# Cross-attention and a ternary feed-forward layer: the weights turned by DMA transposes instead of TensorE, and the loops written out

## What was changed

The sign step's output is now turned by two DMA transposes per chunk, issued by SyncE behind the loads of the same step: one of 128 rows by 1024 columns (gate and value weights) to `w_up`, one of 128 by 512 (output weights) to `w_down`. TensorE's `turn_w` and ScalarE's `place_w_up` and `place_w_down` are gone, with the waits on them. The sign step waits for both transposes of the chunk before, and TensorE waits for all 32 ahead of stage two. All hardware loops are replaced by written-out steps on every engine.

```diff
-def steps(eng, first, last, step):
-    with eng.Fori(first // 2, last // 2) as turn:
-        for half in range(2):
-            step(Tile(turn, half))
...
+            def turn_w(t):
+
+                chunk = t.n - WCHUNKS
+                sp.wait_ge(tern_ready, chunk + 1)
+                up = w_up[:, :, :, :].rearrange("p m k n -> p (m k) n")
+                sp.dma_start_transpose(up[:, :, chunk * P:(chunk + 1) * P],
+                                       tern[:, 0:2, :].rearrange("p m n -> p (m n)")).then_inc(w_turned, 16)
+                sp.dma_start_transpose(w_down[:, chunk, :].rearrange("p (r n) -> p r n", n=P), tern[:, 2, :]).then_inc(w_turned, 16)
+
             def second_pass(t):
                 loads(t, t.n + 2 - WCHUNKS, tern_ready, t.n + 1 - WCHUNKS)
+                turn_w(t)
...
             def signs(t):
                 chunk = t.n - WCHUNKS
                 act.wait_ge(w_rounded, chunk + 1)
-                wait(act, w_turned, chunk * 2)
+                wait(act, w_turned, chunk * 32)
                 act.activation(tern[:], w_in[:, t.half, :, :], ACT.Sign, bias=-ROUND).then_inc(tern_ready, 1)
...
             def second_pass(t):
                 exps(t, 0)
-                place_w_up(t)
-                place_w_down(t)
                 high_o(t.ahead(-1))
                 exps(t, 1)
...
-            straight(0, 4, first_pass)
-            steps(pe, 4, 16, first_pass)
+            straight(0, 16, step)
             straight(16, 17, lambda t: step(t, spread_totals, totals_read))
-            straight(17, 18, second_pass)
-            steps(pe, 18, 28, second_pass)
-            straight(28, 32, second_pass)
+            straight(17, 32, step)
...
-            pe.wait_ge(w_up_placed, WCHUNKS)
-            pe.wait_ge(w_down_placed, WCHUNKS)
+            pe.wait_ge(w_turned, WCHUNKS * 32)
```

More of the change, by code:

```diff
@@ L169, in build @@
         w_used, tot_ready, tot_spread, gamma_step, gamma_ready = (sem(n) for n in ("w_used", "tot_ready", "tot_spread", "gamma_step", "gamma_ready"))
-        w_rounded, tern_ready, w_turned, w_up_placed, w_down_placed = (sem(n) for n in ("w_rounded", "tern_ready", "w_turned", "w_up_placed", "w_down_placed"))
+        w_rounded, tern_ready, w_turned = sem("w_rounded"), sem("tern_ready"), sem("w_turned")
         means_ready, step_x_ready, step_h_ready = sem("means_ready"), sem("step_x_ready"), sem("step_h_ready")
@@ L244, in _ @@
             straight(0, 2, first_pass)
-            steps(sp, 2, 14, first_pass)
+            straight(2, 14, first_pass)
             straight(14, 16, between)
-            steps(sp, 16, 26, second_pass)
+            straight(16, 26, second_pass)
             straight(26, 32, second_pass)
@@ L255, in store @@
                 sp.dma_start(y[bass.ds(t.n, 1)].rearrange("t p n -> p t n"), y_out[:, t.half:t.half + 1, :]).then_inc(stored[t.half], 16)
-            steps(sp, 0, TILES, store)
+            straight(0, TILES, store)
             for s in stored:
@@ L304, in _ @@
             straight(0, 2, step)
-            steps(pool, 2, 20, step)
+            straight(2, 20, step)
             straight(20, 33, step)
@@ L349, in _ @@
                 straight(0, 1, lambda t: gated(t, c))
-            straight(0, 2, step2)
-            steps(pool, 2, 28, step2)
-            straight(28, 32, step2)
+            straight(0, 32, step2)
         @block.scalar
@@ L448, in _ @@
                 act.activation(wcH[:, hd, :], (O, Y)[hd % 2][:], ACT.Copy).then_inc(wch_ready, 1)
-            straight(0, 4, first_pass)
-            steps(act, 4, 16, first_pass)
-            straight(16, 17, between)
-            straight(17, 18, second_pass)
-            steps(act, 18, 30, second_pass)
-            straight(30, 32, second_pass)
+            straight(0, 16, first_pass)
+            straight(16, 32, second_pass)
             def square(t):
@@ L513, in _ @@
             straight(31, 32, high_o)
-            straight(32, 33, place_w_up)
-            straight(32, 33, place_w_down)
             act.wait_ge(q_turned, TILES)
@@ L527, in _ @@
             act.wait_ge(means_ready, 2)
-            straight(0, 2, step2)
-            steps(act, 2, 28, step2)
-            straight(28, 32, step2)
+            straight(0, 32, step2)
         @block.tensor
@@ L612, in project @@
                         last.then_inc(wc_done, 1)
[L614 to L630, removed]
             def spread_totals(t):
@@ L656, in totals_read @@
                 pe.wait_ge(gamma_step, 1)
[L658 to L666, removed]
             pe.wait_ge(ident_made, 2)
@@ L740, in _ @@
             straight(30, 31, lambda t: project(t, (0, 1, 2, 3)))
-            straight(32, 33, turn_w)
             pe.wait_ge(o_scaled, TILES)
@@ L751, in _ @@
             pe.wait_ge(x_done, TILES)
-            straight(0, 2, step2)
-            steps(pe, 2, 28, step2)
-            straight(28, 32, step2)
+            straight(0, 32, step2)
         @block.vector
@@ L873, in _ @@
                 low_wc(hd)
-            straight(0, 4, first_pass)
-            steps(dve, 4, 16, first_pass)
+            straight(0, 16, first_pass)
             straight(16, 17, lambda t: step(t, weights_totals, weights_scales, round_w))
             straight(17, 18, second_pass)
-            steps(dve, 18, 28, second_pass)
+            straight(18, 28, second_pass)
             straight(28, 31, second_pass)
@@ L1008, in _ @@
                 straight(2, 3, stage)
-            straight(0, 2, step2)
-            steps(dve, 2, 28, step2)
-            straight(28, 32, step2)
+            straight(0, 32, step2)
 _INS = ['x', 'ctx_512', 'L0_xattn_Wc', 'L0_xattn_bc', 'L0_ffn_gate_w', 'L0_ffn_gate_b', 'L0_ffn_val_w', 'L0_ffn_val_b',
```

## The computation

```python
def bit_linear(x, w, b):
    gamma_x = clip(max(abs(x), axis=-1, keepdims=True), 1e-05, None)
    scale_x = 127.0 / gamma_x
    x_dq = clip(round(x * scale_x), -128.0, 127.0) / scale_x
    gamma_w = clip(mean(abs(w)), 1e-05, None)
    w_dq = clip(round(w / gamma_w), -1.0, 1.0) * gamma_w
    return einsum('bsd,hd->bsh', x_dq, w_dq) + b

scores = einsum('bghsd,bgtd->bghst', heads(layernorm(x)), groups(ctx)) / sqrt(32)
out = einsum('bghst,bgtd->bghsd', softmax(scores), groups(ctx))
x = x + merge(out) @ Wc.T + bc                       # Wc 512x512
n = layernorm(x)
gate = silu(bit_linear(n, gate_w, gate_b))           # gate_w, val_w 2048x512
val = bit_linear(n, val_w, val_b)
x = x + bit_linear(gate * val, out_w, out_b)         # out_w 512x2048
```

## Where the time went without the edit

| what | value |
|---|---|
| median of three runs | 710.76 us |
| the profiled execution's own time | 716.2 us |
| its span in the profile | 714.4 us |
| TensorE (PE) busy | 671.0 us, 94% |
| VectorE (DVE) busy | 590.4 us, 83% |
| ScalarE (ACT) busy | 458.0 us, 64% |
| GpSimd (POOL) busy | 418.0 us, 59% |
| mean granted TensorE clock | 0.986 |

### Its profile

The page is one execution under the profiler, slowest core; times in us unless marked ns, Lnnn a source line. Parts: engine busy times, 40 slices in busy tenths (PEclk is TensorE's granted clock), DMA queues, the critical chain, the costliest instruction groups (busy, mean ns, idle before and its releaser), DMA issues. The chain is left out here.

```text
span 714.4 us, 15849 instructions
## 1 busy us (share of the span) xinstructions
PE 671.0 (94%) x4848; PEld 377.2 (53%) x4882; DVE 590.4 (83%) x1178; ACT 458.0 (64%) x730; POOL 418.0 (59%) x427
## 2 busy tenths in 40 slices
PE   4889999999999999958999999999999999999996
PEld 3556666665666656534545454545454545454452
DVE  3478888888888888746899999999999999999983
ACT  2366665565666666652768686868686767677663
POOL 3244555444444444123777777777777777777773
PEclk9999999999999999988899999999999999999999
DMA  7234544443443433130000000000000000000000
GB/s 245 79 100 145 162 141 132 132 150 116 134 132 132 132 118 113 50 118 0 16 17 29 15 29 15 29 15 29 19 25 29 15 29 15 29 15 29 16 31 29
DMA packets 45673, 50.14 MB, mean 70 GB/s; under 512 B 3664, under 2 KB 28240, under 8 KB 45392
## 3 DMA queue, kind: packets, MB, share of 16 engines
q1 hardware_dynamic: 44832, 48.25, 21.1%
q10 hardware_dynamic: 816, 1.57, 0.6%
HBM read 41.42 MB, written 8.39 MB: 70 GB/s over the span
## 5 line engine op out<-in xcount | busy, mean ns | idle before, releaser
L326 POOL TENSOR_TENSOR h<-PT,w_in 128x512 f32<-128x512 f32 x128 | 167.1, 1316 | 51.8 <-ACT PT L483 51.6
L488 ACT ACTIVATE h<-h,quant_h 128x1024 f32<-128x1024 f32 x64 | 70.1, 1141 | 104.1 <-DVE quant_h L948 104.1
L297 POOL TENSOR_TENSOR oL<-h,oH 128x512 fp32r<-128x512 f32 x32 | 43.2, 1349 | 157.5 <-ACT oH L381 157.5
L710 PE MATMUL ST<-w_up,v_side 128*128 128x512 bf16 x511 | 132.2, 381 | 0.1
L710 PE MATMUL S<-w_up,v_side 128*128 128x512 bf16 x480 | 125.5, 381 | 5.5 <-DVE PT L923 3.5
L375 ACT ACTIVATE PT<-ST 128x1024 f32<-128x1024 f32 x64 | 65.7, 1027 | 90.8 <-PE ST L576 90.4
L727 PE MATMUL Y<-w_down,hT 128*128 128x512 bf16 x511 | 116.1, 380 | 0.2 <-ACT hT L495 0.2
L932 DVE TENSOR_REDUCE peak_c<-h 128x1 f32<-128x512 f32 x128 | 87.0, 680 | 24.4 <-POOL h L326 24.4
L332 POOL TENSOR_SCALAR w_in<-h 128x1024 bf16<-128x1024 f32 x64 | 66.6, 1047 | 54.2 <-ACT h L488 54.2
L923 DVE SCALAR_TENSOR_TENSOR PT<-S,step_x,b_up 128x512 f32<-128x512 f32 x128 | 95.5, 746 | 2.1 <-PE S L710 0.7
L926 DVE SCALAR_TENSOR_TENSOR w_in<-ST,step_x,b_up 128x512 f32<-128x512 f32 x128 | 95.1, 743 | 1.2 <-PE ST L710 0.5
(11 more groups left out here) (99 smaller groups left out, 1177.6 us busy)
## 6 DMA issues: line engine op xcount, KB each, us to landing
h<-in_x SPq DMA_DIRECT2D x32, 256.0 KB, 2.7
w_in<-in_L_ffn_gate_w SPq DMA_DIRECT2D x32, 256.0 KB, 2.9
w_in<-in_L_ffn_val_w SPq DMA_DIRECT2D x32, 256.0 KB, 3.3
w_in<-in_L_ffn_out_w SPq DMA_DIRECT2D x32, 256.0 KB, 3.7
out<-y_out SPq DMA_DIRECT2D x32, 256.0 KB, 2.0
k_side<-in_ctx SPq DMA_DIRECT2D x32, 64.0 KB, 2.4
v_side<-in_ctx SPq DMA_DIRECT2D x32, 64.0 KB, 2.8
X<-in_L_xattn_Wc ACTq DMA_DIRECT2D x1, 1024.0 KB, 6.4
```

What stands on the lines that cost most here:

```text
L326: pool.tensor_tensor(h[t.half][:, c, :], gate[:, c, :], val[:, c, :], ALU.mult).then_inc(h_ready, 1)
L488: act.activation(half_h, half_h, ACT.Identity, bias=ROUND, scale=quant_h[:, t.half:t.half + 1]).then_inc(hr_ready, 1)
L710: last = pe.matmul(B[c % 2], xqT[:, t.half, k * P:(k + 1) * P], w_up[:, part, k, c * 512:(c + 1) * 512], start=(k == 0), stop=(k == KD - 1))
```

## Forecast, written ahead of the run

The prediction took a 10.4 us ring of sign step, queue and DMA transposes to bound attention tiles 16 to 31: 16 us more, less 2 us for feed-forward loops and tail, giving 724 us, range 692 to 790.

## On the chip

Change in run time: +0.49%.

| kernel | median, us | runs | ratio to the kernel before | 95% interval |
|---|---|---|---|---|
| before | 711.59 | 20 | | |
| after | 716.12 | 20 | 1.0049 | 1.0029 to 1.0068 |

The kernel became half a per cent slower. The profiled execution of before took 716.2 us, 4.6 us above this median; TensorE's granted clock was lower in stretches of it (0.85, against 1.00 in the kernel after, from 326 to 345 us), so the two spans are not compared here. The pitches of the tiles are: the time from one tile to the next.

What follows compares the result with a forecast made beforehand.

Steps and rivals of the forecast that it cites:

- taking transposes from TensorE offers 1.1 us a tile: Attention tiles 16 to 31: without TensorE's twelve transposes and ScalarE's two copies, 1.1 us a tile, about 17 us, on offer.
- the ring of sign step, queue and transposes: Attention tiles 16 to 31: sign step, load and transpose issues, and landing repeat every 10.4 us, above the present 9.36 us.
- 1.0 us a tile, 16 us in all: Attention tiles 16 to 31: the ring holds up ScalarE's exponentials, so each tile loses 1.0 us, 16 us more.
- 6.3 us of landing: In the ring: transposes at three quarters of the loads' rate land 6.3 us after the last load is issued.
- another 1 us: In the ring: two more issues, for the DMA transposes, about 1 us.
- a short ring: Attention tiles 16 to 31: transposes land within 4 us, ring under 8.3 us, kernel about 693 us; chance of faster 0.37.
- the full 17 us: Gain over 16 attention tiles at 1.1 us each if the ring does not hold them up, about 693 us.
- the feed-forward stage changes little: Feed-forward stage: TensorE busy nine tenths throughout, only its loops change; with the shorter tail, 2 us gained.
- The 2 us given to loops and tail: Feed-forward stage's written-out loops and the shorter tail: together 2 us less.

## Afterwards

### Why the prediction had the direction and not the cause

The measured loss has one main cause: the second pass, the tiles that also prepare the weights, came to be set by a cycle of VectorE and TensorE, and that cycle grew longer, because GpSimd's product now ran into VectorE's scale-and-round step and stretched it from 1.28 to 2.08 us. A tile took 10.00 us instead of about 9.45. With plain copies in place of the DMA transposes the kernel took 716.18 us, the 716.12 us of the change itself; with GpSimd's product made to wait for the step as well it took 707.24 us, at 9.20 us a tile. The collision was removed only in that kernel with plain copies, not beside the DMA transposes; the two have the same time, pitch and step.

**The sum.** With nothing but the loops written out the kernel took 709.83 us, so moving the transposes cost 6.3 us. Here VectorE's scaling of the attention output marks the tiles; in order, the marks of tiles 16, 28 and 31 in the kernel after, then in the one with loops alone:

```profile
166.88 0.68 DVE L744 TENSOR_TENSOR h<-O,h 128x512 f32<-128x512 f32 x1
...
286.88 0.68 DVE L744 TENSOR_TENSOR h<-O,h 128x512 f32<-128x512 f32 x1
...
309.78 0.69 DVE L744 TENSOR_TENSOR h<-O,h 128x512 f32<-128x512 f32 x1
```

```profile
166.72 0.68 DVE L802 TENSOR_TENSOR h<-O,h 128x512 f32<-128x512 f32 x1
...
277.89 0.68 DVE L802 TENSOR_TENSOR h<-O,h 128x512 f32<-128x512 f32 x1
...
303.28 0.69 DVE L802 TENSOR_TENSOR h<-O,h 128x512 f32<-128x512 f32 x1
```

Twelve tiles take 120.00 instead of 111.17 us, 8.8 more. The last three, with no later tile to normalize ahead, take 22.90 instead of 25.39 us, 2.5 less. That leaves 6.3 us, the whole difference; against the kernel before, written-out loops give back about 1.5 us of it.

**That taking transposes from TensorE offers 1.1 us a tile** was the first false step. It is true that TensorE set the old pitch: with loops alone it hardly waits in the second pass and a tile takes 9.26 us, against 8.22 us without weights. But the cycle of VectorE and TensorE, which the first pass had without its scale-and-round step, was just beneath: 9.20 us when the step takes 1.27. So not 1.1 us but 0.06 us a tile could be won. The prediction set the pitch of a pass without that step as the floor of one that has it.

**That the ring of sign step, queue and transposes would set the new pitch at 10.4 us** was the second, and the step on which the sign of the forecast rested: the sign step waits for the transposes of the chunk before, and those stand on the queue behind three weight loads that wait for the sign step. From this the forecast took 1.0 us a tile, 16 us in all; measured were about 0.55 us a tile in twelve tiles, and from another cause. Timeline of the kernel after, once round the ring:

```profile
220.99 1.49 ACT L397 ACTIVATE tern<-w_in 128x1536 bf16<-128x1536 f32 x1 [1.04 <-DMA w_down<-tern]
...
221.63 1.28 POOL L296 TENSOR_TENSOR X<-h,bc 128x512 f32<-128x512 f32 x1
...
222.94 0.33 SPq L194 DMA_DIRECT2D h<-in_x  x1
...
224.61 0.43 SPq L209 DMA_DIRECT2D w_in<-in_L_ffn_gate_w  x1
...
226.03 1.88 SPq L229 DMA_TRANSPOSE w_up<-tern  x1
...
231.00 1.48 ACT L397 ACTIVATE tern<-w_in 128x1536 bf16<-128x1536 f32 x1 [1.06 <-DMA w_down<-tern]
```

The parts that wait for one another are the sign step, 1.49 us, the issues of the three weight loads, 1.42 us (224.61 to 226.03 us), and 4.97 us from the first transpose's issue to the next sign step: 7.9 us here. In the twelve tiles whose sign steps start from 171 to 281 us it is 7.9 to 9.8 us, 8.8 us in the mean, so less than the 10.00 us of a tile. The rest is slack: the sign step ends at 222.48 us, and the first load that needs it is issued 2.13 us later, as the queue's head, the load of x, waits for GpSimd's addition L296. ScalarE, which bore the wait, still waited for TensorE behind it, over 2 us a tile. The forecast ring was too long by a term counted twice: its 6.3 us of landing run from the issue of the last load and so hold the two transposes' issues, for which it added another 1 us. Without it the forecast's own parts give 9.3 us (1.51, three times 0.5, and 6.3), under the 9.36 us of before, and so no loss. The landing was priced about right, 5.0 to 7.0 us from the end of the last load's issue. With plain copies, the product behind the step and only one of the step's three instructions kept, the sign step waited for the copies as before (32.2 us in 12 tiles), and the tile fell to 8.40 us. That the tile came to 10.00 us, near the forecast 10.4, is chance: the direction was right for another reason, and the size too large, 724 us against 716.12.

**That a short ring would bring the full 17 us**, the other side of the forecast, would have failed too: without the collision, plain copies gave 707.24 us, not 693, because the tile stood at 9.20 us.

**That the feed-forward stage changes little** held: its tiles take 11.71 us with loops written out, 11.68 and 11.73 in turn before. The 2 us given to loops and tail were half of what came: 1.5 us for the loops and 2.5 us in the last three tiles.

**How the collision came about** is read from timelines. In the kernel before:

```profile
218.71 1.02 ACT L401 ACTIVATE w_up<-T 128x1024 bf16 x1 [1.09 <-PE T L625]
...
219.63 0.59 ACT L407 ACTIVATE w_down<-DEN 128x512 bf16 x1
...
220.10 0.63 ACT L381 ACTIVATE oH<-h 128x512 fp32r<-128x512 f32 x1
```

And in the kernel after:

```profile
217.59 0.63 ACT L383 ACTIVATE oH<-h 128x512 fp32r<-128x512 f32 x1 [1.20 <-DVE h L744]
```

Before, ScalarE copied the turned weights, 1.02 and 0.59 us, ahead of the high part of the attention output, and this began 1.3 us after VectorE had scaled that output (218.78 to 220.10 us). Now it begins at once (217.56 to 217.59 us), and GpSimd's product, which follows it, starts 0.3 us ahead of the scale-and-round step instead of 0.9 us after the step's start. A spare ScalarE copy meant to restore the old distance put the product off to 0.63 us after the step's start, it met the third instruction, and the kernel took 722.17 us; so this link is argued, not shown.

Left open: a second buffer for the signs, another place in the queue, or a later product was not tried beside the DMA transposes. With the collision removed there, their ring, 8.8 us in the mean and 9.8 us at the longest, would lie close to the 9.20 us of the cycle and might set some of the tiles (an estimate from the sums above).

### What to carry to other kernels

Before work is taken from the engine that sets the pitch, look for the next cycle beneath it: follow one tile through the engine that waits least after it, in its program order, and add up what stands between two of its waits for the first engine. Work that is moved also moves what followed it, so ask which instructions of VectorE and GpSimd will now run at the same time. A wait that shows in the list costs nothing as long as its engine waits again for another one later in the same tile, and nobody waits for what it made in between. And add up a ring only from parts that wait for one another, each once: what merely stands ahead in the same queue may be waiting for something else.

### What the runs showed of the hardware

A VectorE scale-and-round instruction of 128x512 fp32, SBUF to SBUF, takes 0.48 us; one that comes while GpSimd runs a product or an addition on SBUF took 1.23 to 1.52 us, ending 0.28 us after GpSimd's did. The other way round, GpSimd's product took 1.51 instead of 1.29 us when it came second. The Trainium skill, "SBUF — State Buffer", section "Who interferes with whom", says that VectorE in one of its two-port modes, which its tensor_scalar instructions can enter, contends with GpSimd for a shared port pair, and that the one that issues first holds it for its whole instruction while the other is blocked. Which mode the step ran in no trace shows, but as to the order the traces agree: 2.08 us when the product starts 0.3 us ahead of the step, 1.27 us when it starts 0.9 us or more behind.

Transposing in the DMA was somewhat dearer than copying: the two transposes landed 5.0 and 3.5 us after their issue, plain copies of the same bytes 4.4 and 4.1 us. From the first issue to the next sign step it was 6.0 us against 5.3 us, each the mean of the ten tiles from 165 to 273 us in which that step waited for them. SyncE took longer to issue them, 1.59 and 1.36 us in the median against 0.63 and 0.68, and the DMA engines were busier, 0.68 against 0.56 from 190 to 290 us. The Trainium skill, "Advanced Engine Details and Errata", section "X-Bar Transpose (TRN2)", says that such DMAs are as fast as regular ones; here the two took 0.7 us longer, and the measurement decides. The equal kernel times do not bear on it, as neither ring set the pitch.
